# Two six-layer stacks on eight cores: a new order of products, copies and feed-forward hops in every slot

## The edit

The order of the work in a slot is changed on TensorE, ScalarE, VectorE and GpSimd; the products themselves, their tiles and their types stay. On TensorE the projection of the next slot leads the slot; then comes the value projection or the turning of the softmax weights, then the scores or the weights-times-values products, then the turning of queries and keys, and the output projection and the feed-forward products stand at the end. Weights times values move out of the slot that turns the weights into the next one. The output projections go to slots 17 and 19 of each group of eight, and the five feed-forward products to slots 20, 21, 22, 24 and 26, with the hops of the other engines between them. The high half of the split input is copied on ScalarE where VectorE did it. The condition under which the shared bank counts as free is written anew to match.

```diff
 KBUF = 3
-STAGE_AHEAD = 4
-NORM_AT, TURN_AT, VALUES_AT, SCORES_AT, PT_AT, OUT_AT = 2, 3, 4, 8, 11, 15
-MEAN_AT, GATES_AT, GATED_AT, DOWN_AT = 20, 25, 26, 27
+HIGH_AHEAD, LOW_AHEAD = 4, 2
+NORM_AT, TURN_AT, VALUES_AT, SCORES_AT, PT_AT, PV_AT, KEEP_AT, OUT_AT = 2, 3, 5, 8, 10, 11, 13, (17, 15)
+MEAN_AT, VAR_AT, GATES_AT, GATED_AT, DOWN_AT = 20, 21, 22, 24, 26
...
+        def pair_job(n, at):
+
+            j, q = divmod(n - at, 8)
+            return j if q == 0 and 0 <= j < STEPS // 2 else None
+
+        def out_job(n):
+
+            for odd in range(2):
+                k, q = divmod(n - OUT_AT[odd], 4)
+                if q == 0 and k % 2 == odd and 0 <= k < STEPS:
+                    return k
+            return None
+
...
-
-        SLOTS = BLOCKS + DOWN_AT + 2
+            for slot in range(n, n - 4, -1):
+                if slot < n and 0 <= slot - TURN_AT < BLOCKS:
+                    return eng.wait_ge(S["qkev_done"], slot - TURN_AT + 1)
+                if (slot < n or second) and value_job(slot) is not None:
+                    return eng.wait_ge(S["vev_done"], value_job(slot) + 1)
+                if (slot < n or second) and group_job(slot, PT_AT) is not None:
+                    return eng.wait_ge(S["ptev_done"], group_job(slot, PT_AT) + 1)
+
+        SLOTS = BLOCKS + DOWN_AT + 4
...
                     pe.wait_ge(S["oev_done"], k + 1)
                     if k % TILES == 0:
...
                         pe.wait_ge(S["y_done"], 2 * k)
-                    left = (4 * k + OUT_AT - GATED_AT - 1) // 8 + 1
+                    left = (n - GATES_AT - 1) // 8 + 1
                     if left > 0:
...
                 def gates(j):
                     pe.wait_ge(S["xn_done"], j + 1)
-                    pe.wait_ge(S["y_done"], 2 * min(2 * j + 3, STEPS))
+                    pe.wait_ge(S["y_done"], 4 * (j + 1))
...
                 for n in range(SLOTS):
+                    if n + 1 < BLOCKS:
+                        project(n + 1)
                     if value_job(n) is not None:
                         value_rows(n, value_job(n))
                     if group_job(n, PT_AT) is not None:
                         turn_weights(n, group_job(n, PT_AT))
-                    if n + 1 < BLOCKS:
-                        project(n + 1)
                     if group_job(n, SCORES_AT) is not None:
                         scores(group_job(n, SCORES_AT))
+                    if group_job(n, PV_AT) is not None:
+                        values(group_job(n, PV_AT))
                     if 0 <= n - TURN_AT < BLOCKS:
                         turn_queries_keys(n, n - TURN_AT)
-                    k, q = divmod(n - OUT_AT, 4)
-                    if q == 0 and 0 <= k < STEPS:
-                        out_project(k)
-                    for what, at in ((mean, MEAN_AT), (variance, MEAN_AT + 1), (gates, GATES_AT), (gated, GATED_AT), (down, DOWN_AT)):
-                        j, q = divmod(n - at, 8)
-                        if q == 0 and 0 <= j < STEPS // 2:
-                            what(j)
-                    if group_job(n, PT_AT) is not None:
-                        values(group_job(n, PT_AT))
+                    if out_job(n) is not None:
+                        out_project(n, out_job(n))
+                    for what, at in ((mean, MEAN_AT), (variance, VAR_AT), (gates, GATES_AT), (gated, GATED_AT), (down, DOWN_AT)):
+                        if pair_job(n, at) is not None:
+                            what(pair_job(n, at))
...
+                def high_input(j):
+
+                    t0 = FT * (j % CHUNKS)
+                    if j >= CHUNKS:
+                        act.wait_ge(S["z_done"], 2 * (j - CHUNKS + 1))
+                    late = 1 if t0 == 0 else 0
+                    nc.scalar.copy(XH[0:64, t0:t0 + FT], Z[0:64, t0:t0 + FT]).then_inc(S["xh_done"], 1)
+                    nc.scalar.copy(XH[64:P, t0 + late:t0 + FT], Z[64:P, t0 - 1 + late:t0 + FT - 1]).then_inc(S["xh_done"], 1)
+
+                def gelu(j, f):
+                    n = FCH[f][1]
+                    if f == 0:
+                        act.wait_ge(S["g_ps"], j + 1)
+                    nc.scalar.activation(GL[0:n, f, :], hidden(f), ACT.Gelu,
+                                         bias=CC[0:n, j // CHUNKS % 2, 5 + f:6 + f]).then_inc(S["gl_done"], 1)
 
                 nc.scalar.preload_act_table_set(LN_EXP)
+                high_input(0)
                 for p in range(PIECES):
                     high_weights(p)
                 squares(0)
                 for n in range(SLOTS):
-                    for what, at in ((rstd, MEAN_AT + 2), (gelu, GATES_AT + 1)):
-                        j, q = divmod(n - at, 8)
-                        if q == 0 and 0 <= j < STEPS // 2:
-                            what(j)
+                    hidden_at = pair_job(n, GATES_AT + 1)
                     if group_job(n, SCORES_AT + 1) is not None:
                         weigh(group_job(n, SCORES_AT + 1))
+                    if pair_job(n, VAR_AT + 1) is not None:
+                        rstd(pair_job(n, VAR_AT + 1))
+                    if n + 1 < BLOCKS:
+                        squares(n + 1)
                     if value_job(n) is not None:
                         keep_values(value_job(n))
                     if group_job(n, PT_AT) is not None:
                         keep_weights(group_job(n, PT_AT))
+                    if pair_job(n, MEAN_AT + 1) is not None:
+                        squared_rest(pair_job(n, MEAN_AT + 1))
+                    if pair_job(n, VAR_AT + 1) is not None:
+                        shifted_rest(pair_job(n, VAR_AT + 1))
+                    if hidden_at is not None:
+                        gelu(hidden_at, 0)
+                    if pair_job(n, GATES_AT + 2) is not None:
+                        nc.scalar.preload_act_table_set(LN_EXP)
                     if group_job(n, 2) is not None:
                         inverse_norms(group_job(n, 2))
-                    if n + 1 < BLOCKS:
-                        squares(n + 1)
-                    j, q = divmod(n - MEAN_AT - 1, 8)
-                    if q == 0 and 0 <= j < STEPS // 2:
-                        squared_rest(j)
-                    j, q = divmod(n - MEAN_AT - 3, 8)
-                    if q == 0 and 0 <= j < STEPS // 2:
-                        shifted_rest(j)
+                    if pair_job(n + HIGH_AHEAD, 0) is not None and n + HIGH_AHEAD >= 8:
+                        high_input(pair_job(n + HIGH_AHEAD, 0))
                     if 0 <= n - TURN_AT < BLOCKS:
                         keep_queries_keys(n - TURN_AT)
-                    k, q = divmod(n - PT_AT - 3, 4)
+                    if hidden_at is not None:
+                        gelu(hidden_at, 1)
+                        gelu(hidden_at, 2)
+                    k, q = divmod(n - KEEP_AT, 4)
                     if q == 0 and 0 <= k < STEPS:
                         keep_outputs(k)
...
             @block.vector
             def _(dve):
-                def stage_input(j):
+                def low_input(j):
 
                     t0 = FT * (j % CHUNKS)
-                    if j >= CHUNKS:
-                        dve.wait_ge(S["z_done"], 2 * (j - CHUNKS + 1))
                     late = 1 if t0 == 0 else 0
                     here, there = slice(t0, t0 + FT), slice(t0 + late, t0 + FT)
                     src = slice(t0 - 1 + late, t0 + FT - 1)
-                    nc.vector.tensor_copy(XH[0:64, here], Z[0:64, t0:t0 + FT]).then_inc(S["xh_done"], 1)
-                    nc.vector.tensor_copy(XH[64:P, there], Z[64:P, src]).then_inc(S["xh_done"], 1)
                     dve.wait_ge(S["xh_done"], 2 * j + 2)
                     nc.vector.tensor_tensor(XL[0:64, here], Z[0:64, t0:t0 + FT], XH[0:64, here], ALU.subtract)
                     nc.vector.tensor_tensor(XL[64:P, there], Z[64:P, src], XH[64:P, there], ALU.subtract).then_inc(S["xl_done"], 1)
...
 
+                low_input(0)
                 for n in range(SLOTS):
-                    if n == 0:
-                        stage_input(0)
-                    k, q = divmod(n - OUT_AT - 1, 4)
-                    if q == 0 and 0 <= k < STEPS:
-                        add_attention(k)
-                    for what, at in ((less_mean, MEAN_AT + 1), (gate, GATED_AT + 1), (add_hidden, DOWN_AT + 1)):
-                        j, q = divmod(n - at, 8)
-                        if q == 0 and 0 <= j < STEPS // 2:
-                            what(j)
-                    j, q = divmod(n + STAGE_AHEAD, 8)
-                    if q == 0 and j < STEPS // 2:
-                        stage_input(j)
                     if n < BLOCKS:
                         rotate(n)
+                    if pair_job(n, MEAN_AT + 1) is not None:
+                        less_mean(pair_job(n, MEAN_AT + 1))
+                    if pair_job(n, GATED_AT + 1) is not None:
+                        gate(pair_job(n, GATED_AT + 1))
+                    if group_job(n, SCORES_AT + 1) is not None:
```

(23 more changed lines are left out.)

## What the kernel has to compute

```python
def attn_layer(x, Wqkv, qs, ksc, Wo):
    q, k, v = (sh(t) for t in jnp.split(x @ Wqkv, 3, -1))     # 16 heads of 64
    q, k = l2norm(q) * qs, l2norm(k) * ksc
    q = q * cos * scale + rotate_half(q) * sin * scale
    k = k * cos * inv + rotate_half(k) * sin * inv
    out = local_attention(q, k, v)                            # softmax over 64 keys for each window of 32
    return out.transpose(0, 2, 1, 3).reshape(b, n, INNER) @ Wo

def ffn_layer(x, g, bln, W1, b1, W2, b2):
    mu = x.mean(-1, keepdims=True)
    var = ((x - mu) ** 2).mean(-1, keepdims=True)
    xn = (x - mu) / jnp.sqrt(var + 1e-05) * g + bln
    a, gate = jnp.split(xn @ W1 + b1, 2, -1)
    return a * jax.nn.gelu(gate, approximate=False) @ W2 + b2

for i in range(6):
    x = attn_layer(shift_tokens(x), Wqkv[i], q_scale[i], k_scale[i], Wo[i]) + x
    x = ffn_layer(shift_tokens(x), ln_g[i], ln_b[i], W1[i], b1[i], W2[i], b2[i]) + x
...
x = x + _L0_attn_a_ref(_layernorm(x), ...)
x = x + _L0_ffn_ref(_layernorm(x), ...)          # the stack
x = x + _L0_attn_b_ref(_layernorm(x), ...)
x = x + _L0_ffn_ref(_layernorm(x), ...)          # the stack again
x = x + _L1_attn_a_ref(...); x = x + _L1_ffn_ref(...); x = x + _L1_attn_b_ref(...); x = x + _L1_ffn_ref(...)
```

## Where the time went without the edit

| | before |
|---|---|
| time, median of 3 runs | 3266.12 us (3264.56 to 3266.87) |
| the profiled execution: its own time, its span | 3276.38 us, 3274.3 us on the slowest core |
| busy over the span: PE, PEld, DVE, ACT, POOL | 85%, 57%, 65%, 52%, 43% |
| granted TensorE clock, mean of each core | 0.908 to 0.920 |
| inside the first stack, 700 to 1000 us: PE, PEld, DVE, ACT, POOL busy | 267.76, 207.51, 225.11, 195.89, 209.23 us of 300.00 |
| granted clock in that stretch | 1.00 |

### Its profile

One profiled execution on the slowest core, in us unless ns is written; L12 is line 12 of the kernel. 1 busy time (PEld: TensorE's weight loads), 2 busy tenths in 40 slices (PEclk: granted clock), 3 DMA queues, 4 the chain that ended last, 5 costly groups with the idle time before them and its releaser, 6 DMA issues. The chain is left out here.

```text
span 3274.3 us, 95297 instructions; the slowest of 8 cores (3246.8 to 3274.3 us)
## 1 busy us (share of the span) xinstructions
PE 2792.1 (85%) x39408; PEld 1876.9 (57%) x39408; DVE 2122.0 (65%) x3947; ACT 1693.9 (52%) x3013; POOL 1415.4 (43%) x1532
## 2 busy tenths in 40 slices
PE   6986899898989987899878888989898779858985
PEld 2444677666767764243356666766676534435773
DVE  5744776777777762977267777777777377254535
ACT  3354566666666652255556666666666434412221
POOL 1004766676776651000086767676766200022310
PEclk9897988999999996699879999999999889977876
DMA  1003222222222221000032223222322120010000
GB/s 49 2 2 97 61 67 75 66 76 79 75 73 74 61 61 44 1 2 1 32 92 62 73 69 84 77 82 64 90 54 61 42 65 1 5 63 7 2 2 7
DMA packets 88725, 163.48 MB, mean 50 GB/s; under 512 B 21092, under 2 KB 23599, under 8 KB 86888
## 3 DMA queue, kind: packets, MB, share of 16 engines
q1 hardware_dynamic: 88296, 157.40, 16.9%
HBM read 55.84 MB, written 0.52 MB: 17 GB/s over the span
## 5 line engine op out<-in xcount | busy, mean ns | idle before, releaser
L694 POOL TENSOR_TENSOR f_t<-f_t 128x512 f32<-128x512 f32 x384 | 489.6, 1275 | 396.3 <-DVE f_t L560 395.5
L1338 ACT ACTIVATE h_e<-banks 128x1024 f32<-128x1024 f32 (+1 forms) x288 | 281.7, 978 | 319.3 <-PE banks L1240 231.6
L708 POOL TENSOR_TENSOR f_qn<-f_t,f_rn 128x512 f32<-128x512 f32 x384 | 400.6, 1044 | 16.0
L1355 DVE TENSOR_REDUCE h_nm<-banks 128x1 f32<-128x512 f32 (+3 forms) x640 | 359.1, 603 | 69.6 <-PE banks L1278 42.3
L291 PE MATMUL banks<-c_ident,f_qn 128*128 128x128 f32 x1536 | 252.9, 289 | 103.1 <-ACT f_pt L464 92.4
L578 DVE TENSOR_REDUCE f_nm<-banks 128x8 f32<-128x512 f32 x192 | 132.4, 690 | 321.4 <-PE banks L309 321.2
L451 ACT COPY f_vt<-banks 128x512 f32<-128x512 f32 x192 | 112.9, 588 | 414.3 <-PE banks L284 413.8
L557 DVE TENSOR_TENSOR f_t<-banks,f_lt 128x512 f32<-128x512 f32 x384 | 259.9, 677 | 33.6 <-ACT f_sq L434 17.5
L291 PEld LDWEIGHTS banks<-c_ident,f_qn 128*128 128x128 f32 x1536 | 166.0, 143 | 200.9 <-issue 121.7
L1278 PE MATMUL banks<-h_ks,h_qs 128*128 128x512 bf16 (+3 forms) x640 | 244.8, 402 | 29.2 <-DVE h_nm L1355 15.4
L560 DVE TENSOR_TENSOR f_t<-banks,f_lt 128x512 f32<-128x512 f32 x384 | 261.3, 681 | 0.0
(11 more groups left out here) (256 smaller groups left out, 6034.6 us busy)
## 6 DMA issues: line engine op xcount, KB each, us to landing
f_v<-f_vt SPq DMA_DIRECT2D x576, 128.0 KB, 2.4
f_v<-f_vt SPq DMA_DIRECT2D x384, 64.0 KB, 2.0
f_wraw<-in_f_wa SPq DMA_DIRECT2D x60, 256.0 KB, 3.0
f_w<-in_f_w SPq DMA_DIRECT2D x12, 533.0 KB, 4.2
f_wo<-in_f_wo SPq DMA_DIRECT2D x12, 512.0 KB, 7.2
h_stack<-in_h_stack SPq DMA_DIRECT2D x3, 1536.0 KB, 8.5
f_k<-in_f_wa SPq DMA_DIRECT2D x2, 1536.0 KB, 7.8
h_tab<-in_h_tab SPq DMA_DIRECT2D x2, 1024.0 KB, 6.6
```

Source lines behind the costliest of these rows:

```text
L694: nc.gpsimd.tensor_tensor(T3[:, n % 3, :], T1[:, n % 2, :], T2[:, n % 2, :], ALU.add).then_inc(S["t3_done"], 1)
L708: nc.gpsimd.tensor_tensor(QN[:, m % 2, :].rearrange("p (h d) -> p h d", d=DH), T3[:, m % 3, :].rearrange("p (h d) -> p h d", d=DH), RN[:, ...
L1338: nc.scalar.activation(E[:, n % EBUF, :, :, c0:FT], ps[:, :, :, c0:FT], ACT.Exp, scale=scale).then_inc(S["exp_done"], 1)
L1355: nc.vector.tensor_reduce(out=NM[:, cq % 2, k, qt, h:h + 1], in_=ps[:, 0:w], axis=AX, op=ALU.max, negate=True).then_inc(S["job_done"], 1)
```

## A guess before measuring

The prediction took TensorE's stream, standing still mainly at the shared bank, to bound the stacks: 384 slots x 0.45 us = 173 us off, giving 3093 us, with filling and draining under 20 us. It gave no range, only an adverse case of 3304 us.

## On the chip

The kernel now needs 4.6% less time.

The kernel after takes 3115.28 us (median; 3111.77 to 3116.98) against 3265.61 us: ratio 0.9538, 95% interval 0.9522 to 0.9555, 151 us less.

A forecast was written before the change was run, and what follows sets the result against it.

The forecast's parts named there:

- The bound: In the two layer stacks, TensorE's stream sets the pace and stands still mainly at the shared bank, 0.78 us a slot.
- The mechanism: On TensorE, a projection and mostly an output or feed-forward product, or small-tile products, now stand between uses of the shared bank.
- The size: Over 384 slots, 0.45 of the 0.78 us idle per slot goes, 173 us off.
- What takes the place of the waits: VectorE, three quarters busy, and the in-order lists become new waits; GpSimd has slack, idle 87.0 us of 400 before one line.
- The other side: Scores, maxima, exponent and sums cross four engines within two slots; a slot longer by 0.1 us gives 3304 us; no chance given.
- the ends: Filling and draining two more slots costs under 20 us.

## Afterwards

### Why the prediction was right, and where its sizes were off

**The cause.** The kernel became 151 us faster (3265.61 to 3115.28) because TensorE stopped waiting for ScalarE to empty the one PSUM bank that transposes and value projections share. The idle of its weight loads before uses of that bank fell from 318.9 to 134.0 us; in it the waits for copies fell from 255.1 to 31.3 us, while waits for GpSimd's products grew from 63.8 to 102.7. Nothing was taken off any engine that could account for it: TensorE has the same 39408 products (its busy time, with modelled ends, reads 2792.1 and 2739.9 us), VectorE lost 18 us of work (2122.0 to 2104.0) and ScalarE gained 43 (1693.9 to 1737.2).

**The bound.** The prediction held that TensorE's in-order stream sets the pace of the stacks and stands still at the shared bank, 0.78 us in a slot. That was right, but for one part: over the run it was 310.9 us before the two kinds of turning, 0.81 us in each of 384 slots, and 63.8 us of that waited for GpSimd's normalised queries and weights, not for the bank. The clock is no rival: at a granted clock of 1.00 in both kernels a slot went from 4.81 to 4.39 us.

**The mechanism.** It held that products which need another bank, put between two uses of the shared one, cover the copy. Three runs on the kernel after that each took such a product away bear this out. With the projection put behind the bank's first job, the kernel was 132 us slower; with weights times values at the slot end, 103 us; with the output and feed-forward products moved ahead of the turning of queries and keys, 123 us. These sum to more than the whole gain, so they aren't shares of it. That every passage from one use to the next needs its own cover, and that losing one kind breaks a set of them, is how this reads; no run shows it apart. The lead of the projection alone, put into the kernel before, left a slot at 4.85 us at full clock, against 4.81: it covered the wait before the turning of the weights (127.4 to 45.8 us) and laid bare the one before queries and keys (183.5 to 241.1). Cores that kept the clock of the kernel before took 3248.5 to 3269.7 us with it, against 3246.8 to 3274.3 without.

**The size.** It forecast that 0.45 of the 0.78 us would go, 173 us. The idle before the turnings fell by 178.8 / 384 = 0.47 us, so the term was met, in part by luck: no working stood behind the 0.45, and the waits for copies before the turnings alone fell by 217.7 us (247.1 to 29.4), 0.57 us in a slot, of which GpSimd's waits took 0.10 back. The mis-sized step is that the sum booked the 173 us whole as time. A slot became 0.42 us shorter at full clock, 161 us over 384 slots, and the kernel 151; the 10 us between weren't traced. Some idle came back before other products: the gate products waited for ScalarE's normalised rows 31.5 us where it was 5.3, and the small-tile products, which now stand behind other work, were entered with more idle, weights times values 71.6 us (49.6) and scores 62.2 us (45.0). One line gained beside it: the mask product that opens the scores, 52.6 to 0.5 us.

**What takes the place of the waits.** It named VectorE, three quarters busy, as the new wait, and held that GpSimd has slack. The trace names GpSimd's product instead: of the 132.1 us left before the turnings, 85.4 us wait for normalised weights. This is a passage of the kernel after (core 7):

```profile
722.26 1.05 POOL L704 TENSOR_TENSOR f_pn<-f_pr,f_ri 128x512 f32<-128x512 f32 x1
...
723.36 0.42 PEld L329 LDWEIGHTS banks<-c_ident,f_pn 128*128 128x128 f32 x4 [0.51 <-POOL f_pn L704]
```

The product, the normalised weights, ends at 723.31 and their turning starts at 723.36. VectorE did wait, 249.6 us before its first rotation for GpSimd's tables, but little of it reached TensorE: its projections stood 12.1 us for VectorE's rotations.

**The other side, and the ends.** The strongest case against held that scores, maxima, exponent and sums, crossing four engines in two slots, would lengthen a slot by 0.1 us. It did not come: a slot became shorter. The prediction also counted two more slots to drain; the constants give one (30 against 29 behind the last projection), and the way from the last projection to the last feed-forward product didn't grow: 2537.9 to 2605.3 us before, 2387.4 to 2446.5 after.

**What it did not see.** TensorE's order and ScalarE's list belong together. With TensorE's two moves (the leading projection, weights times values ahead of the turning) undone and ScalarE's new list kept, the kernel was 277 us slower than after and worse than before the change. The copy of the values stood behind squares of a projection that came later: with the copies put ahead of the squares as well, the kernel took about 3206 us, 186 us less, and some 60 us less than before. So the rest of the change is worth about that much in such an order. It is the spread of the output and feed-forward products, the trade of slots between value projection and turned weights, the copy that went from VectorE to ScalarE, and the lists of VectorE and GpSimd; how the 60 us divide among these wasn't tried.

### What to carry to other kernels

Where several products share one bank that another engine must empty, list for each pair of neighbouring uses what independent work stands between them and compare it with the time from product to next use (about 1 us here). Moving one such piece can cover one passage and bare the next, as the projection's lead did here, so lay out the whole ring at once. Then put the emptying engine's list into the same order, or the copy waits for work that comes later.

### What the runs showed of the hardware

A block of 64 small-tile products can be entered with a gap that the profile ties to no engine's work. Behind a full-array product of 512 columns that starts at 700.99 us, one such entry is this (timeline after):

```profile
700.75 0.40 PE L293 MATMUL banks<-f_wl,f_xh 128*128 128x512 f32 x1
700.76 0.19 PEld L294 LDWEIGHTS banks<-f_wh,f_xh 128*128 128x128 f32 x1
...
701.31 1.02 PEld L346 LDWEIGHTS banks<-f_pt,f_v 64*64 64x64 f32 x64 [0.37 <-issue]
```

In a projection the weight loads follow one another every 0.23 us; this one came 0.55 us after the last. In the kernel after, the gap stands before all 192 blocks, 71.6 us in sum, 0.37 us each; with weights times values at the slot end it stood before 98 of them, 26.1 us. The Trainium skill says, on its page "TensorE: Matmul & The Clock Gate" in the section "The mechanism", that a weight load overlaps running products only when its row group differs, or, a few lines earlier, when it goes to a background weight buffer. The gap before a 64-row tile behind a full-array product fits the first, without showing it to be the cause. In the projections here full-array loads do overlap full-array products (the load at 700.76 under the product of 700.75), which the first alone would not allow.

With the projection's lead alone, two cores of each die (0, 1, 4, 5) ran the first stack at a granted clock near 0.81 and the second at 1.00, the other four the reverse. 1.00 is the level of 2.4 GHz and 0.50 that of 1.2 GHz; 0.81 is neither, and no mean of the two: eighteen windows of 0.25 us in a row on core 4, from 700.50 to 705.00 us, all show it. One of them (columns as before, for TensorE's products):

```profile
703.00:703.25 0.25, 0.25 (x3) 0.81 0.00 0
```

On core 4 a slot took 650 / 120 = 5.42 us at 0.81 and 4.85 at 0.99. TensorE was busy in both, 582.64 and 563.59 us of 650. Ahead of the first stack, in the first 280 us, core 4 had TensorE busy 233.10 us at 0.83 and core 3, which kept 1.00 in the first stack, 225.23 us at 0.90. In the kernel before it is seen too: from 490 to 540 us cores 6 and 7 had a mean clock of 0.84, the other six 1.00. The Trainium skill tells, on "TensorE: Matmul & The Clock Gate" in the section "Seeing it yourself", of a limiter that holds a whole die at 13/16, or 0.8125; the value agrees, the extent, two cores of a die at a time, doesn't. Why a kernel falls into it stays open.
